# Weight parts split in two slots, key pages addressed in bytes, ScalarE's page loads spread over five slots

## The chip, the cores and the metric

One core of a Trainium2 chip runs the kernel; times are device microseconds from the run of that core. The core has five instruction streams: TensorE (PE in the profile), VectorE (DVE), ScalarE (ACT), GpSimd (POOL) and SyncE (SP). SP does nothing here but load registers, wait and issue DMAs. ScalarE issues DMAs too, from the same in-order stream that feeds its arithmetic. Each stream is written by hand and runs in order; they meet only at semaphores.

## The reference, cut to what matters

```python
q = einsum('bsd,ed->bse', x, Wq); k = ... Wk; v = ... Wv      # B 64, S 32, HID 512; 32 query heads, 8 key heads, D 128
q, k = rope(rmsnorm(q, q_norm_w), pos), rope(rmsnorm(k, k_norm_w), pos)
kc = k_cache[block_table]                                     # 64 pages of 32 keys; each batch element names 16 pages
vc = v_cache[block_table]
scores = q . concat(kc, k) * SCALE, masked by cache_seqlens
o = softmax(scores) . concat(vc, v)
x = x + einsum('bse,de->bsd', o, Wo)
x = x + small_session_network(x)                              # the second layer, about 60 us at the end
```

All matrix products are float32 products made of three passes: each operand is held as a high part (a rounded float32r) and a low part (the rest), and high x high, high x low and low x high are summed.

## The kernel before, in words

Batch elements are taken four at a time (a tile `t`, 16 of them, NT) and key heads two at a time (a pair `p`, 4 of them, NP), so there are 64 tiles `T` in order, pair by pair. For each tile the four batch elements `b` times the two key heads make 8 units (`UN`), called slots below, `u` = 0 to 7. In slot `u` TensorE makes the scores of unit `u`, turns the probabilities of `u-1`, multiplies `u-2` with the values, and does a piece of the projection of the next tile (`PROJ`) or of the output product of the tile before (`OUTP`). VectorE masks the scores and normalises; ScalarE takes the exponential and empties PSUM; GpSimd gathers the value pages and does the rotary sums. `pairs` unrolls tiles 0, 1, 14 and 15 of each pair and loops over tiles 2 to 13 two at a time; `ahead` is 2 within a pair, 1 in tile 14 and 0 in tile 15.

The keys lie in `kd`, a DRAM tensor of pages of 64 KB (128 rows of 512 bytes), made by the kernel: one chunk of 8 pages of the next pair is loaded into `KIN` in each even tile, split into parts by ScalarE (`kh`, slot 4) and VectorE (`kl`, slot 5), and stored from `KOUT` in the odd tile. For every tile each of the four batch elements needs 16 pages, each by its own DMA: `load_k` reads page numbers from `PAGE` into registers, and issues one DMA for each. SP issues those of b = 0, 2, 3 (48 in a tile), ScalarE those of b = 1 (16 in a tile, four in each of the slots 3 to 6). A load of b may start when the scores of b of the tile before are made (`t_s`).

At the change of a pair new weights come in. The projection's weights are 12 units of 128 x 512 (`UNITS`, third j = unit // 4), the output's 8 heads. Each is loaded by SP into a staging area (`STAGE` holds two; `KIN` takes heads 2 and 5; parts of `QU` take units 6, 7, 8, 11), its high part copied by ScalarE (`wh`, `woh`), its low part subtracted by VectorE or GpSimd (`wl`, `wol`), and only then may SP load the next into the same area (`split`, `wo_split` are those waits). Before, `UNITS_OF` and `HEADS` name the slot of both parts. The units are split in tiles 14 and 15 of the pair before, the heads in tile 1. TensorE waits for the low part of a unit in the piece of `PROJ` or `OUTP` that uses it.

In SP's `tile` the order is: pages of b = 3 (first eight), the table `TAB` and the input `XR` of a later tile, pages of b = 3 (last eight), the accumulator out, `KIN`, pages of b = 0 of the next tile (two halves), the accumulator in, pages of b = 2; at the pair's change the weight loads stand between these.

## Time and profile before

| | |
|---|---|
| median of 3 runs | 2470.31 us (2470.24 to 2471.07) |
| the profiled execution | 2470.88 us |
| its span, first to last instruction | 2468.7 us |
| TensorE busy | 2315.7 us, 94% of the span |
| VectorE, ScalarE, GpSimd busy | 1808.3, 1131.4 and 1108.8 us |
| chain that ended last | PE 43%, SP's issuing 30%, "issue" 14%, VectorE 6% |
| costliest lines of that chain | SP at line 344 (key page loads) 22.7%, TensorE's projection and output products 16.8% |
| DMA | 538.24 MB, mean 218 GB/s; the 16 DMA engines about 75% busy |

Busy time counts arithmetic only: an engine that issues DMAs or waits is not busy. "Issue" in the chain is time in which an engine's stream waited for nothing that the profile shows. The granted clock of TensorE was 0.978 of full speed over the span.

### The profile page before, as it was taken

What the parts mean: (1) busy time and instruction counts of PE and PEld (TensorE: products, weight loads), DVE (VectorE), ACT (ScalarE), POOL (GpSimd) and SP (SyncE); (2) the same over time, 40 slices, a digit from 0 to 9 for tenths busy, and PEclk for the clock granted to TensorE, in tenths of its full rate; (3) what the DMA queues carried; (4) which work ended last, traced back from release to release, by engine and by line L of the source; (5) the groups of instructions that cost most, each with busy time, mean ns of one, the idle gap of its engine ahead of it and who ended that gap; (6) DMA issues with size and microseconds to landing.
All of it is one profiled execution on the core that took longest, in us unless ns stands there. A gap on an engine that the chain in (4) does not pass through costs nothing.

```text
span 2468.7 us, 64386 instructions
## 1 busy us (share of the span) xinstructions
PE 2315.7 (94%) x15361; PEld 2080.8 (84%) x15361; DVE 1808.3 (73%) x5843; ACT 1131.4 (46%) x2725; POOL 1108.8 (45%) x1341
## 2 busy tenths in 40 slices
PE   2699999999899999999899999999998999999996
PEld 2589999989788999998788999888888999999982
DVE  7667777767776777777676777777777677777766
ACT  3244444444444444444444444444444444444445
POOL 5344454444453454444444445444445344444450
PEclk7799999999999999999999999999999999999999
DMA  8877777778776777777777777777777677777753
GB/s 252 276 222 212 215 230 218 211 210 237 234 235 205 216 222 220 214 215 229 239 221 224 208 217 232 218 208 218 230 238 238 189 215 211 212 207 212 217 169 126
DMA packets 723517, 538.24 MB, mean 218 GB/s; under 512 B 78704, under 2 KB 638080, under 8 KB 723200
## 3 DMA queue, kind: packets, MB, share of 16 engines
q1 hardware_dynamic: 538176, 330.11, 45.0%
q0 software_dynamic: 37408, 134.78, 18.0%
q10 hardware_dynamic: 147680, 70.84, 10.2%
q14 instruction: 200, 1.64, 0.2%
q8 instruction: 53, 0.87, 0.1%
HBM read 492.43 MB, written 47.19 MB: 219 GB/s over the span
## 4 chain that ended last, share of the span: by engine, by line
PE 43%; SPq 30%; issue 14%; DVE 6%; ACTq 2%; DMA 2%; ACT 2%; POOL 1%; DVEq 0%; POOLq 0%
SPq L344 23%; PE pF L1224 17%; PE pO L1316 9%; PE pS L1224 8%; PE pPT L1297 4%; SPq L340 4%; PE pO L1317 2%; ACTq L344 2%; PE pQ L1269 1%; DVE PB L945 1%; PE pPN L1298 1%; DVE QU L979 1%; SPq L396 1%; SPq L391 0%; DMA STAGE<-in_wqkv 0%
## 5 line engine op out<-in xcount | busy, mean ns | idle before, releaser
L750 ACT ACTIVATE PB<-PB,BIAS 128x544 f32<-128x544 f32 x512 | 384.3, 751 | 698.4 <-DVE BIAS L945 697.6
L945 DVE CUSTOM_DVE_ANT_0 PB<-pS,MASK 128x544 f32<-128x544 f32 x512 | 369.8, 722 | 354.3 <-PE pS L1224 350.0
L1316 PEld LDWEIGHTS pO<-PTS,VV 128*128 128x128 f32 x4096 | 532.0, 194 | 83.4 <-DVE OTL L928 48.7
L1316 PE MATMUL pO<-PTS,VV 128*128 128x128 f32 x4096 | 551.9, 278 | 36.9 <-DVE OTL L928 35.9
L612 POOL DMA_INDIRECT VV<-in_vc,IDXC x256 | 275.1, 1074 | 586.7 <-PE pO L1317 430.9
L1224 PE MATMUL pS<-KK,QTH 128*128 128x288 f32 (+1 forms) x2048 | 459.6, 314 | 2.1 <-DVE QTL L928 0.9
L633 POOL TENSOR_TENSOR RSTD<-RV,EXPO 128x4 f32<-128x4 f32 (+1 forms) x192 | 184.3, 960 | 561.8 <-DVE RV L983 561.8
L1224 PE MATMUL pF<-WH,XH 128*128 128x512 f32 x768 | 316.9, 413 | 58.3 <-DVE XL L928 18.3
L1297 PE MATMUL pPT<-IDENT,PB 128*128 128x128 f32 x2048 | 334.7, 286 | 0.0
L1224 PEld LDWEIGHTS pS<-KK,QTH 128*128 128x128 f32 x2048 | 324.4, 192 | 3.3 <-issue 3.0
L1224 PE MATMUL pF<-WH,XL 128*128 128x512 f32 x768 | 315.1, 410 | 0.0
L1224 PE MATMUL pF<-WL,XH 128*128 128x512 f32 x768 | 309.5, 403 | 0.0
L1224 PE MATMUL pS<-KK,QTL 128*128 128x288 f32 (+1 forms) x1024 | 299.3, 292 | 0.0
L734 ACT ACTIVATE PTS<-pPT 128x512 f32<-128x512 f32 x512 | 296.5, 579 | 0.3 <-PE pPN L1298 0.3
L1297 PEld LDWEIGHTS pPT<-IDENT,PB 128*128 128x128 f32 x2048 | 288.8, 209 | 0.2
L645 POOL TENSOR_TENSOR QU<-QU,TAB 128x512 f32<-128x512 f32 (+1 forms) x192 | 252.0, 1313 | 69.8 <-DVE QU L989 61.6
L960 DVE TENSOR_SCALAR PB<-PB,RS 128x544 f32<-128x544 f32 x512 | 262.6, 513 | 18.0
L734 ACT ACTIVATE OTH<-pO 128x128 fp32r<-128x128 f32 x512 | 140.2, 274 | 215.9 <-PE pO L1317 210.3
L1224 PE MATMUL pF<-WOH,OTH 128*128 128x512 f32 x512 | 215.6, 421 | 16.4 <-POOL WOL L655 15.7
L1224 PEld LDWEIGHTS pF<-WH,XH 128*128 128x128 f32 x768 | 146.4, 191 | 85.5 <-issue 19.9
L1224 PE MATMUL pF<-WOL,OTH 128*128 128x512 f32 x512 | 209.6, 409 | 0.0
L1224 PE MATMUL pF<-WOH,OTL 128*128 128x512 f32 x512 | 204.6, 400 | 0.0
(110 smaller groups left out, 3871.0 us busy)
## 6 DMA issues: line engine op xcount, KB each, us to landing
KK<-kd SPq DMA_DIRECT2D x3088, 64.0 KB
KK<-kd ACTq DMA_DIRECT2D x1008, 64.0 KB
ACC<-accd SPq DMA_DIRECT2D x64, 256.0 KB
accd<-ACC SPq DMA_DIRECT2D x64, 256.0 KB, 2.7
XR<-in_xT SPq DMA_DIRECT2D x63, 256.0 KB, 3.1
TAB<-tabd SPq DMA_DIRECT2D x63, 256.0 KB, 3.0
kd<-KOUT SPq DMA_DIRECT2D x26, 512.0 KB, 4.1
STAGE<-in_wqkv SPq DMA_DIRECT2D x13, 512.0 KB, 4.3
```

Of the source, the lines that this page charges most:

```text
L340: _, ids = nc.values_load_multi_w_load_instructions(row, engines=(e.engine,), min_val=0, max_val=PAGES - 1, skip_runtime_bounds_check_beca ...
L344: e.dma_start(KK[:, b, lo + i, :, :, :].rearrange("p h l k -> p (h l k)").bitcast(F32), kd[bass.ds(p * PAGES + page, 1)].rearrange("a d n ...
L612: nc.gpsimd.indirect_dma_start(out=VV[:, b, :, :].rearrange("p k c -> p (k c)"), out_offset=None, in_=vc, in_offset=bass.IndirectOffsetOnA ...
L633: nc.gpsimd.tensor_tensor(RSTD[:, h0:h0 + n], RV[:, h0:h0 + n], EXPO[:, 0:n], ALU.pow).then_inc(g_rstd, 1)
L645: nc.gpsimd.tensor_tensor(u, by_head(QN[:, cols], n), c, ALU.mult).then_inc(g_u, 1)
L734: return nc.scalar.activation(dst, src, ACT.Copy, **kw)
L750: nc.scalar.activation(PB[:, u % 2, :], PB[:, u % 2, :], ACT.Exp, bias=BIAS[:, u:u + 1], scale=-1.0, accum_out=RSUM[:, u:u + 1]).then_inc( ...
L945: nc.vector.tensor_tensor_reduce(out=PB[:, u % 2, :], in0=pSC, in1=MASK[:, u // 2 % 2, :], scale=-SCALE, scalar=3e38, op0=ALU.add, op1=ALU ...
L960: nc.vector.tensor_scalar(PB[:, u % 2, :], PB[:, u % 2, :], RS[:, u:u + 1], None, ALU.mult).then_inc(v_norm, 1)
L1224: last = mm(dst, a, b, start=(i == 0), stop=(i == total - 1))
L1297: turn(pPT[:, k * P:(k + 1) * P], PB4[:, u % 2, k, :], IDENT[:, :])
L1316: mm(pO[:, 0:P], VV[:, b, k, hk * D:(hk + 1) * D], PTS[:, u % 2, k, :], start=(k == 0), stop=False)
```

## The change

Three things are changed, and the order around them. First, a table `PLACE` is made at the start by four VectorE operations from `PAGE`: for every pair the byte offset of each page in `kd`. `load_k` reads these offsets and uses them as they are, on a view of `kd` and of the destination as bytes. Second, ScalarE loads its 16 pages in slots 3 to 7, as 4, 3, 3, 3 and 3. Third, high parts (`HIGH`, `HEADS_HIGH`) and low parts (`LOW`, `HEADS_LOW`) have slots of their own, the low parts mostly one slot after the high ones; which engine takes a low part changes for some; the loads of units 6 and 7 are made apart; on SP the second half of the pages of b = 3 comes before `TAB` and `XR`, and in tile 1 of a pair the load of head 5 too; SP's wait for head 5 ahead of `KIN` is gone; ScalarE's high parts come after its PSUM copies of the slot, and GpSimd's low parts before its rotary work.

```diff
+PAGE_BYTES = P * 4 * S * 4
...
+        PLACE = sb("PLACE", [B, NP * NPP], I32)
...
-        kd = nc.dram_tensor("kd", ((NP * CHUNKS + 2) * CHUNK, P, 4 * S), F32, kind="Internal").ap()
+        kd_tensor = nc.dram_tensor("kd", ((NP * CHUNKS + 2) * CHUNK, P, 4 * S), F32, kind="Internal")
+        kd = kd_tensor.ap()
+        kd_bytes = kd_tensor.reshape([(NP * CHUNKS + 2) * CHUNK * PAGE_BYTES // 4]).bitcast(U8).ap()
...
-        UNITS_OF = {1: [[], [], [0, 1], [], [], [2, 3], [], [4, 5]], 0: [[], [6, 7, 8], [9, 10, 11], [], [], [], [], []]}
-        ON_POOL = (1, 3, 5, 7, 10)
-        ON_DVE = (0, 2, 4, 6, 8, 9, 11)
-        HEADS = [[0, 1], [2], [3], [4], [5], [6], [7], []]
+        HIGH = {1: [[], [0, 1], [], [], [2, 3], [], [4, 5], [6]], 0: [[7, 8], [9, 10], [11], [], [], [], [], []]}
+        LOW = {1: [[], [], [0, 1], [], [], [2, 3], [], [4, 5]], 0: [[6], [7, 8], [9, 10], [11], [], [], [], []]}
+        ON_POOL = (1, 2, 3, 5, 7, 9)
+        ON_DVE = (0, 4, 6, 8, 10, 11)
+        HEADS_HIGH = [[0, 1], [2], [3, 4], [5], [], [6, 7], [], []]
+        HEADS_LOW = [[0, 1], [2], [3, 4], [], [5], [], [6, 7], []]
+        HEADS_POOL, HEADS_DVE = (1, 3, 4, 7), (0, 2, 5, 6)
...
-            row = bass.at_runtime_partition(PAGE[0:1, lo:hi], t * BT + b)
-            _, ids = nc.values_load_multi_w_load_instructions(
-                row, engines=(e.engine,), min_val=0, max_val=PAGES - 1,
+            row = bass.at_runtime_partition(PLACE[0:1, bass.ds(p * NPP + lo, hi - lo)], t * BT + b)
+            _, places = nc.values_load_multi_w_load_instructions(
+                row, engines=(e.engine,), min_val=0, max_val=(NP * PAGES - 1) * PAGE_BYTES,
                 skip_runtime_bounds_check_because="the DMA itself checks its address against kd")
-            for i, page in enumerate(ids):
-                e.dma_start(KK[:, b, lo + i, :, :, :].rearrange("p h l k -> p (h l k)").bitcast(F32),
-                            kd[bass.ds(p * PAGES + page, 1)].rearrange("a d n -> d (a n)")).then_inc(d_k[b], 16)
+            for i, at in enumerate(places):
+                e.dma_start(KK[:, b, lo + i, :, :, :].rearrange("p h l k -> p (h l k)").bitcast(U8),
+                            kd_bytes[bass.ds(at, PAGE_BYTES)].rearrange("(d n) -> d n", d=P)).then_inc(d_k[b], 16)
...
                     load_wo(p, 3)
-                if ahead or nxt:
-                    sp.wait_ge(g_rope, T * 3 + 3)
-                    load_tab(t + 1 if ahead else 0)
-                    ...
+                keys(p, T, t, 3, NPP // 2, NPP)
                 if known(t) == 1:
                     wo_split(sp, p, 2, s_step)
                     sp.sem_inc(s_step, 1)
                     load_wo_kin(p, 5)
-                keys(p, T, t, 3, NPP // 2, NPP)
+                if ahead or nxt:
+                    sp.wait_ge(g_rope, T * 3 + 3)
+                    load_tab(t + 1 if ahead else 0)
+                    ...
...
-                    if known(t) != 0:
-                        wo_split(sp, p, 5, s_step)
-                        sp.sem_inc(s_step, 1)
                     sp.dma_start(KIN[:, :], kT[bass.ds(c, 1)].rearrange("a d n -> d (a n)")).then_inc(d_kin[AHEAD - 1], 16)
...
                 if ahead == 1 and nxt:
-                    for k in (2, 3):
-                        split(sp, p + 1, k)
-                        sp.sem_inc(s_step, 1)
+                    sp.wait_ge(g_rope, T * 3 + 5)
+                    sp.sem_inc(s_step, 1)
+                    load_units(sp, p + 1, 6, 1, place(6).unsqueeze(1), d_w[0])
+                    split(sp, p + 1, 3)
+                    sp.sem_inc(s_step, 1)
                     load_units(sp, p + 1, 4, 2, STAGE[:, :, :], d_w[3])
...
-                    load_units(sp, p + 1, 6, 2, AREAS[0], d_w[0])
+                    load_units(sp, p + 1, 7, 1, place(7).unsqueeze(1), d_w[0])
...
-                        load_k(act, p1, t1, 1, (u - 3) * 4, (u - 2) * 4)
+                        lo, hi = ((0, 4), (4, 7), (7, 10), (10, 13), (13, 16))[u - 3]
+                        load_k(act, p1, t1, 1, lo, hi)
...
+            dve.wait_ge(d_page, 16)
+            for p in range(NP):
+                nc.vector.tensor_scalar(PLACE[:, p * NPP:(p + 1) * NPP], PAGE[:, :], float(PAGE_BYTES),
+                                        float(p * PAGES * PAGE_BYTES), ALU.mult, ALU.add).then_inc(v_place, 1)
```

How the rows of the built program move is shown at three places. The first is SP within the loop over tiles 2 to 13, at the loads of pages (ISA is a fused register operation; the name before the arrow is written, the one behind it read). Before:

```order
L340 TENSOR_LOAD PAGE
L344 ISA
L344 DMA KK<-kd 128x128
L344 ISA
L344 DMA KK<-kd 128x128
```

and now:

```order
L351 TENSOR_LOAD PLACE
L355 DMA KK<-kd 128x512 x8
```

The register operation ahead of each DMA is gone, and the tile's shape counts bytes. The second place is ScalarE in tile 1 of a pair, slots 2 and 3 (`WOH` is the high part of the output's weights, `QU<-pF` a copy of the projection). Before:

```order
L734 ACTIVATE PTS<-pPT 128x512 [waits t_pt]
L295 ISA
L734 ACTIVATE WOH<-STAGE 128x512 [waits d_w3]
L763 REGISTER_ALU
L734 ACTIVATE QU<-pF 128x512 [waits t_qkv]
...
L344 DMA KK<-kd 128x128
L734 ACTIVATE WOH<-STAGE 128x512 [waits d_w3]
```

and now:

```order
L746 ACTIVATE PTS<-pPT 128x512 [waits t_pt]
L305 ISA
L746 ACTIVATE WOH<-STAGE 128x512 [waits d_w3] x2
L775 REGISTER_ALU
L746 ACTIVATE QU<-pF 128x512 [waits t_qkv]
...
L355 DMA KK<-kd 128x512 x4
L746 ACTIVATE WOH<-KIN 128x512 [waits d_wk]
```

Heads 3 and 4 are now copied in slot 2, and slot 3 copies head 5. The third place is GpSimd at slot 6 of the same tile (`WOL` is the low part, the three rows on `QU` are the rotary work of the last third). Before:

```order
L645 TENSOR_TENSOR QU<-QU,TAB 128x512 [waits v_qn,d_tab]
L650 TENSOR_TENSOR QU<-QU 128x4x64 [waits v_v,g_u]
L651 TENSOR_TENSOR QU<-QU 128x4x64
L662 REGISTER_ALU
L655 TENSOR_TENSOR WOL<-STAGE,WOH 128x512 [waits a_woh]
```

and now:

```order
L667 TENSOR_TENSOR WOL<-STAGE,WOH 128x512 [waits a_woh]
L657 TENSOR_TENSOR QU<-QU,TAB 128x512 [waits v_qn,d_tab]
L662 TENSOR_TENSOR QU<-QU 128x4x64 [waits v_v,g_u]
L663 TENSOR_TENSOR QU<-QU 128x4x64
```

Head 7's low part, which was last of the slot, now stands ahead of the rotary work.

## Rows read from the trace of the kernel before

**Rows 1.** Busy us (x instructions) by engine in each stretch, clock, DMA share, GB/s
```profile
77.16:162.14 84.98, 69.70 (x433) 62.15 (x432) 53.79 (x173) 35.28 (x86) 37.20 (x44) 0.90 0.84 254
162.14:588.99 426.85, 421.35 (x2857) 385.99 (x2856) 316.33 (x1051) 197.14 (x487) 192.95 (x240) 0.99 0.74 216
588.99:750.02 161.03, 145.55 (x953) 130.24 (x952) 115.34 (x362) 75.78 (x183) 76.87 (x91) 0.98 0.77 229
750.02:1170.35 420.33, 419.27 (x2857) 384.11 (x2856) 317.21 (x1051) 197.31 (x487) 193.12 (x239) 1.00 0.75 220
1170.35:1332.85 162.50, 147.83 (x953) 132.52 (x952) 115.66 (x362) 75.67 (x183) 77.22 (x91) 0.96 0.77 228
1332.85:1758.85 426.00, 421.98 (x2857) 385.61 (x2856) 315.35 (x1051) 196.97 (x487) 192.68 (x240) 1.00 0.74 218
1758.85:1919.41 160.56, 147.16 (x953) 131.72 (x952) 114.76 (x362) 75.55 (x183) 76.97 (x90) 0.97 0.77 232
1919.41:2338.18 418.77, 418.51 (x2857) 384.00 (x2857) 313.64 (x1045) 194.80 (x481) 191.91 (x241) 1.00 0.72 211
2338.18:2468.70 130.52, 106.10 (x598) 70.94 (x596) 87.47 (x260) 61.37 (x126) 34.14 (x41) 0.98 0.49 151
959.22:994.08 34.86, 34.86 (x239) 32.02 (x238) 26.80 (x89) 16.76 (x42) 16.31 (x21) 1.00 0.72 211
...
1289.36:1332.85 43.49, 37.64 (x239) 33.24 (x239) 29.63 (x92) 20.15 (x49) 21.93 (x26) 0.96 0.73 219
```

**Rows 2.** Chain of waits on SP, 1027 to 1034: start, us, what
```profile
1027.24 0.04 SPq L344
...
1027.32 0.03 SPq L344
...
1027.38 0.33 SPq L344
...
1027.76 0.04 SPq L344
...
1029.46 3.85 issue
```

**Rows 3.** Timeline of SP, one TAB load of an even tile and the next
```profile
966.09 0.33 SPq L381 DMA_DIRECT2D TAB<-tabd  x1
...
1038.83 0.33 SPq L381 DMA_DIRECT2D TAB<-tabd  x1
```

**Rows 4.** Timeline of ScalarE in tile 12 of pair 0, its longest wait
```profile
539.27 0.63 ACT L734 ACTIVATE KOUT<-KIN 128x512 fp32r<-128x512 f32 x1 [7.77 <-DMA KIN<-in_kT]
```

**Rows 5.** Timelines in tile 14 of pair 1: SP, ScalarE, GpSimd
```profile
1193.48 0.38 SPq L335 DMA_DIRECT2D STAGE<-in_wqkv  x1
...
1199.30 1.15 ACT L734 ACTIVATE WH<-STAGE 128x512 fp32r<-128x512 f32 x2 [5.61 <-DMA STAGE<-in_wqkv]
...
1193.21 0.92 POOL L651 TENSOR_TENSOR QU<-QU 128x256 f32<-128x256 f32 x1
```

**Rows 6.** Timelines in tile 1 of pair 2: VectorE, TensorE, GpSimd, TensorE
```profile
1306.36 0.69 DVE L928 TENSOR_TENSOR WOL<-STAGE,WOH 128x512 fp32r<-128x512 f32 x1 [2.04 <-ACT WOH L734]
...
1310.02 1.16 PE L1316 MATMUL pO<-PTS,VV 128*128 128x128 f32 x8 [1.51 <-DVE OTL L928]
...
1325.05 1.28 POOL L655 TENSOR_TENSOR WOL<-STAGE,WOH 128x512 fp32r<-128x512 f32 x1
...
1326.47 0.68 PE L1224 MATMUL pF<-WOH,OTH 128*128 128x512 f32 x1 [3.92 <-POOL WOL L655]
```

**Rows 7.** Timelines in the first tile: SP, then VectorE
```profile
92.78 0.64 SPq L381 DMA_DIRECT2D TAB<-tabd  x1
...
94.76 3.97 SPq L344 DMA_DIRECT2D KK<-kd  x8
...
99.94 0.97 DVE L999 TENSOR_TENSOR QU<-QU,TAB 128x256 f32<-128x256 f32 x1 [7.12 <-DMA TAB<-tabd]
```

**Rows 8.** Line 335, loads of projection weights, issue to landing
```profile
DMA to landing us min/median/max: 3.7/4.2/5.9
```

More of the change, by code:

```diff
@@ L8 @@
 F32, F32R = mybir.dt.float32, mybir.dt.float32r
-I32, U32 = mybir.dt.int32, mybir.dt.uint32
+I32, U32, U8 = mybir.dt.int32, mybir.dt.uint32, mybir.dt.uint8
 ALU = mybir.AluOpType
@@ L175, in cond_resid_kernel @@
             sem("v_" + n) for n in ("kl", "pn", "max", "norm", "otl", "rs", "ss", "var", "qn", "v"))
-        v_qtl, v_xl, v_wl, v_wol, v_op, v_mask, v_idx, v_angle, v_tabs, v_own = (
-            sem("v_" + n) for n in ("qtl", "xl", "wl", "wol", "op", "mask", "idx", "angle", "tabs", "own"))
+        v_qtl, v_xl, v_wl, v_wol, v_op, v_mask, v_idx, v_angle, v_tabs, v_own, v_place = (
+            sem("v_" + n) for n in ("qtl", "xl", "wl", "wol", "op", "mask", "idx", "angle", "tabs", "own", "place"))
         g_rstd, g_u, g_rope, g_new, g_kl, g_wl, g_wol = (
@@ L275, in landed @@
             elif k in (6, 7):
-                e.wait_ge(d_w[0], (p + 2) * 16)
+                e.wait_ge(d_w[0], (p * 2 + (k - 5)) * 16)
             else:
@@ L297, in wo_split @@
         def wo_split(e, p, hmax, step=None):
-            e.wait_ge(v_wol, p * REP + (hmax // 2 + 1))
+            e.wait_ge(v_wol, p * REP + sum(h <= hmax for h in HEADS_DVE))
             if hmax:
@@ L303, in wo_split @@
                     e.sem_inc(step, 1)
-                e.wait_ge(g_wol, p * REP + (hmax + 1) // 2)
+                e.wait_ge(g_wol, p * REP + sum(h <= hmax for h in HEADS_POOL))
         def by_head(ap, n):
@@ L431, in _ @@
             load_wo(0, 0)
-            sp.wait_ge(d_page, 16)
+            sp.wait_ge(v_place, NP)
             sp.wait_ge(d_kd, AHEAD * 16)
@@ L484, in tile @@
                     load_wo(p, 3)
+                keys(p, T, t, 3, NPP // 2, NPP)
+                if known(t) == 1:
+                    wo_split(sp, p, 2, s_step)
+                    sp.sem_inc(s_step, 1)
+                    load_wo_kin(p, 5)
                 if ahead or nxt:
@@ L707, in tile @@
                         session_weights(range(u, u + 1) if u < 4 else range(2 * u - 4, 2 * u - 2))
+                    if ahead <= 1 and nxt:
+                        for k in LOW[ahead][u]:
+                            if k in ON_POOL:
+                                wl(p + 1, k)
+                    if known(t) == 1:
+                        for h in HEADS_LOW[u]:
+                            if h in HEADS_POOL:
+                                wol(p, h)
                     if ahead or nxt:
@@ L712, in tile @@
                             rope(T + 1, j)
-                    if ahead <= 1 and nxt:
-                        for k in UNITS_OF[ahead][u]:
-                            if k in ON_POOL:
-                                wl(p + 1, k)
-                    if known(t) == 1:
-                        for h in HEADS[u]:
-                            if h % 2:
-                                wol(p, h)
             def after(T):
@@ L841, in tile @@
                         pt(T, u - 1)
-                    if 3 <= u < 7 and (ahead or nxt):
+                    if u >= 3 and (ahead or nxt):
                         if u == 3 and not ahead:
@@ L850, in tile @@
                         p1, t1 = (p, t + 1) if ahead else (p + 1, 0)
-                        load_k(act, p1, t1, 1, (u - 3) * 4, (u - 2) * 4)
-                    if ahead <= 1 and nxt:
-                        for k in UNITS_OF[ahead][u]:
-                            wh(p + 1, k)
+                        lo, hi = ((0, 4), (4, 7), (7, 10), (10, 13), (13, 16))[u - 3]
+                        load_k(act, p1, t1, 1, lo, hi)
                     if u == 4 and par == 0 and c is not None:
@@ L860, in tile @@
                             act.wait_ge(t_op, T)
-                        for h in HEADS[u]:
+                        for h in HEADS_HIGH[u]:
                             woh(p, h)
@@ L865, in tile @@
                             projected(T + 1, j, 1 - par, p=None if ahead else p + 1)
+                    if ahead <= 1 and nxt:
+                        for k in HIGH[ahead][u]:
+                            wh(p + 1, k)
+                    if ahead or nxt:
                         for j in thirds("turn", u):
@@ L1121, in tile @@
                     if known(t) == 1:
-                        for h in HEADS[u]:
-                            if h % 2 == 0:
+                        for h in HEADS_LOW[u]:
+                            if h in HEADS_DVE:
                                 wol(p, h)
                     if ahead <= 1 and nxt:
-                        for k in UNITS_OF[ahead][u]:
+                        for k in LOW[ahead][u]:
                             if k in ON_DVE:
@@ L1130, in tile @@
                         for j in thirds("squares", u):
+                            if ahead == 0 and j == 1:
+                                split(dve, p + 1, 11)
                             squares(T + 1, j)
```

6 lines of the change are left out of this document (1 added, 5 removed).

## The prediction

> **What bounds the kernel now.** I read the stretches first, cut where the first exponential of a tile starts, because every tile holds the same TensorE work. A tile within a pair takes 34.86 us with TensorE busy for all of it [rows 1]: there TensorE is the bound, and nothing the change does can make such a tile shorter. Twelve tiles of that kind are 418.3 us, four 139.4, two 69.7. What the stretches take beyond is what can be won:
>
> - the first two tiles: 84.98, so 15.3 over;
> - the loops over tiles 2 to 13: 426.85, 420.33, 426.00 and 418.77 for pairs 0 to 3, so 8.5, 2.0, 7.7 and 0.5 over, together 18.6;
> - the three changes of pair (tiles 14, 15, 0, 1): 161.03, 162.50 and 160.56, so 21.6, 23.1 and 21.1 over, together 65.8 [rows 1].
>
> That is 99.7 us; the rest of the span is full tiles, the time ahead of the first tile, and the end.
>
> Then I asked which wait ends last in each. In the loops the chain of waits is SP's. One page costs SP 0.52 us: from one register operation to the next, 1027.24 to 1027.76 [rows 2]. An SP pass over two tiles has 96 pages, 50 us of its time. The whole pass, one `TAB` load to the same load two tiles on, is 72.74 us [rows 3], and it holds one branch with 3.85 us behind it [rows 2]. TensorE's two tiles are 69.7. So SP falls about 3 us behind in such a pass, until something of it comes too late: in tile 12 of pair 0 ScalarE waits 7.77 us for `KIN`, a load that SP came to too late [rows 4]. In pair 3 there is no `KIN` and no store, SP's pass is shorter, and only 0.5 us are lost over twelve tiles [rows 1]. This is the best evidence that the 18.6 are SP's.
>
> At a change of pair the same late SP meets the weights. In tile 14 of pair 1 SP issues the load of units 2 and 3 at 1193.48, and ScalarE stands 5.61 us for it with its exponential queued behind [rows 5]. In tile 1 another kind of stall shows: VectorE waits 2.04 us for ScalarE's high part of a head in the same slot, all its masking queued behind, and TensorE waits 1.51 us two steps later; and in slot 7 GpSimd starts the low part of head 7 only at 1325.05, behind the rotary work, while TensorE stands 3.92 us [rows 6]. That tile takes 43.49 us, 8.6 over [rows 1].
>
> **The change part by part.**
>
> *Byte offsets.* The register operation ahead of each page DMA goes; the move and the DMA stay. From 1027.24 to 1027.32 is 0.08 us [rows 2]. 96 pages: 8.0 us less per pass, so 72.7 becomes 64.7, 5 us under TensorE's 69.7, branch included. SP then waits for TensorE, not the reverse, and the late `KIN` goes. The bounds: 0 if the move grows by as much, 8.0 if nothing else changes. What a DMA with byte elements costs to issue is not in this trace; it moves the same rows of 512 bytes. The nearest rows are 0.33 us for a page [rows 2] and 0.38 for weights [rows 5]; at 0.38 the pass would be 69.5 and just hold. I take 0.33. The Trainium skill speaks against a gain here: its page "DMA: Bandwidth & Descriptors", section "Issuing engines are not separate DMA queues", says that the time a sequencer spends on starting a DMA is usually small beside the DMA itself. By that rule the loops would keep their 18.6 us. The trace disagrees: 50 of SP's 72.7 us are that time [rows 2, 3], while the DMA engines are 74 to 77% busy [rows 1]. Loops: minus 18 (0 to 18.6).
>
> *The loads within SP's queue.* `TAB` and `XR` move behind eight pages, 3.97 us before and 3.3 now. In the loops that is covered: SP runs 8 us a pass earlier. The wait for head 5 ahead of `KIN` costs nothing visible. At the start it isn't covered: `TAB` goes out at 92.78 and VectorE already stands 7.12 us for it, at 99.94 [rows 7]. Behind eight more pages (3.97 us [rows 7], less 0.7) and one register load it goes out 3 to 4 us later; ahead of it, SP's page loads between the tables are shorter, 32 pages by 0.08, which may give 2 back. Net plus 2 in the first tile (minus 1 to plus 4). The four VectorE operations on 64 x 16 numbers come while VectorE waits for the first weights: nothing.
>
> *Split slots at tile 1.* Heads 3 and 4 are high in slot 2 and low on GpSimd in slot 2; head 5 high in slot 3, low in slot 4; 6 and 7 high in slot 5, low in slot 6. VectorE has no low part in slot 3, where it waited 2.04. GpSimd takes head 7 ahead of the rotary work, in slot 6: TensorE uses it in slot 7, so the 3.92 goes. What is queued behind GpSimd's low part is the rotary sum of the last third, 1.3 us later; TensorE turns it one slot on, which hides it. ScalarE's slots get shorter: three pages by 0.44 instead of four by 0.52, 0.8 us, and slot 7 takes 1.3 us of pages, where it had none. Of 8.6 us I keep 1.3. Tile 1 of the first pair has the same stalls: 7 of the 15.3 at the start go.
>
> *Split slots at tiles 14 and 15.* Units 2 and 3 are now wanted a slot earlier (4), but SP loads them earlier too: their area is free after the low parts in slot 2, about 12 us into the tile, and with 4.2 to 5.9 us of landing [rows 8] they are there at 18. The 5.61 goes. The new weak place is units 4 and 5. Both low parts before them (2 and 3) are on GpSimd, behind its rotary work, which ends at 1194.13, 23.8 us into the tile [rows 5]. Two low parts at 1.28 us [rows 6] make 26.4, the load lands at 31.0 to 32.7. ScalarE was free for its slot-5 weights at 1199.30 less 5.61, 23.3 us into the tile [rows 5]; one slot later, 4.4, it asks for units 4 and 5 at 27.7 and stands 3 to 5 us. Some 1.5 of it is ScalarE's usual idle time; I count 3, and 1 for what follows. In tile 15 units 7 to 11 are asked for a slot or more after they can land; VectorE's low part of unit 11 in slot 3, its fullest, costs 0.7; I count 1.5. Tile 0 has nothing of this and keeps 0.7. So of some 22 us per change 4 + 1.5 + 0.7 + 1.3 = 7.5 stay, 22.5 for three. Minus 43 (bounds: 0 stays, minus 65.8; half stays, minus 33).
>
> *The sum*, against the profiled execution's own 2470.88: minus 18 (loops), minus 43 (changes), minus 7 plus 2 (start) is minus 66: 2404.9. That execution is 0.6 us above the median of the runs, 2470.31; I give 2405 for a median.
>
> **The rivals.**
>
> *The weight chains stay* (0.18). SP is freed and the loops' 18 go, but at the changes each new weight waits for low part, load and landing in turn, and ScalarE stands again: more waits like that at units 4 and 5, each with a stretch of slower clock behind it (0.96 to 0.98 granted over the changes, 1.00 in a full tile [rows 1]). For it speaks that the chain of load, high, low, load has no slack at units 4 and 5; against it, that tile 1's two stalls are of order alone. With half of the 65.8 left: 2470.9 - 18 - 33 - 5 = 2415; with three quarters, 2431.
>
> *The issue is not shortened* (0.07). If the move takes the register operation's 0.08, SP still drifts: the loops keep 18.6, SP comes late to tile 14, and only tile 1 and the start gain: 3 x 7 for tile 1, 3 x 3 for tiles 14 and 15, 5 at the start, 2470.9 - 35 = 2436. The section of the Trainium skill named above would give the same, since by it SP's issuing is no price at all.
>
> *Slower: the byte DMA is dearer to issue* (0.04). SP is at its limit, so every 0.01 us per page above 0.52 falls on all 96 pages of 32 passes: 31 us. The gains elsewhere, about 48, are spent at 0.54 us per page, an issue of 0.46. At 0.50 it would be 0.58 per page, 184 us, 2607. Against it: the rows moved and their length are the same, and weights of four times the row length take 0.38 [rows 5].
>
> *All goes* (0.09): 2470.9 - 99.7 = 2371, or up to 2385 if only the start keeps its loss.
>
> **How the numbers follow.** The forecast has 0.62, with a range of its own of 2386 to 2418: tiles 14 and 15 may keep 2 to 9 us per change, the start moves by 3. The range of 8 in 10 reaches into the first rival and the last: 2383 to 2434. About 0.2% is what a measurement can tell from no change. Slower by over 0.2%: 0.04; within: 0.02; faster: 0.94.
>
> **What would show it.** Right: one page every 0.44 us on SP; no register operation there; the four loop stretches all within 1 us of 418.3; ScalarE's 7.77 us wait for `KIN` gone; SP waiting for the scores of slots 5 and 7; tile 1 of a pair at 36 us; in tile 14 a wait of ScalarE for units 4 and 5. Wrong: a page DMA above 0.38 us, which fills SP again; SP's waits for GpSimd's low parts in tile 14 holding the pages of b = 2 so long that scores wait for keys; or stalls of the old size at tiles 14 and 15.

## The result: 1.0% faster, a good third of the forecast

| | before | changed |
|---|---|---|
| median of the runs | 2470.69 us (2470.24 to 2472.55) | 2445.46 us (2443.50 to 2447.56) |
| ratio to before | | 0.9897, 95% interval 0.9879 to 0.9914 |
| span of the profiled execution | 2468.7 us | 2441.5 us |

The forecast was 2405 us, in a range from 2383 to 2434. The change is faster, by 25 us instead of 66, and lies outside the range. The same cuts as in [rows 1], at the first exponential of a tile, show where the difference is; the last three rows are one tile out of a loop, tile 1 of pair 2 and tile 1 of pair 3. Columns are as in [rows 1].

```profile
76.89:158.31 81.42, 68.39 (x435) 61.03 (x434) 55.22 (x173) 35.24 (x86) 38.02 (x44) 0.91 0.85 256
158.31:582.75 424.44, 422.26 (x2857) 384.83 (x2856) 319.37 (x1051) 199.27 (x486) 195.10 (x240) 1.00 0.76 221
582.75:737.68 154.93, 145.54 (x959) 130.17 (x957) 116.48 (x361) 76.07 (x183) 78.48 (x90) 0.99 0.80 237
737.68:1161.42 423.74, 421.24 (x2851) 383.98 (x2852) 319.60 (x1051) 199.12 (x486) 194.90 (x240) 1.00 0.75 219
1161.42:1314.50 153.08, 144.81 (x959) 130.45 (x957) 117.46 (x361) 75.95 (x182) 78.79 (x90) 0.99 0.80 237
1314.50:1738.73 424.23, 421.51 (x2853) 383.97 (x2852) 319.02 (x1051) 198.90 (x487) 195.52 (x240) 1.00 0.75 220
1738.73:1889.48 150.75, 143.57 (x954) 127.73 (x953) 116.66 (x361) 75.86 (x182) 79.24 (x90) 1.00 0.80 238
1889.48:2311.96 422.48, 421.72 (x2858) 384.81 (x2857) 316.65 (x1045) 195.75 (x480) 192.50 (x240) 1.00 0.71 210
1055.67:1091.02 35.35, 35.35 (x241) 32.30 (x240) 26.48 (x88) 16.36 (x40) 16.04 (x20) 1.00 0.77 222
1271.03:1314.50 43.47, 38.49 (x245) 34.44 (x243) 31.21 (x92) 20.14 (x48) 22.49 (x25) 0.96 0.77 229
1850.29:1889.48 39.19, 36.52 (x240) 31.94 (x239) 31.78 (x92) 20.04 (x48) 22.59 (x25) 1.00 0.81 242
```

The windows of the change from pair 1 to pair 2, tiles 14, 15 and 0 (tile 1 is the row 1271.03:1314.50 above):

```profile
1161.42:1200.31 38.89, 35.99 (x239) 31.91 (x238) 30.03 (x91) 20.35 (x49) 21.42 (x24) 1.00 0.79 230
1200.31:1235.50 35.19, 35.18 (x240) 32.07 (x239) 29.61 (x92) 18.61 (x45) 19.08 (x22) 1.00 0.91 272
1235.50:1271.03 35.53, 35.14 (x240) 32.02 (x239) 26.61 (x89) 16.85 (x42) 15.81 (x19) 1.00 0.75 222
```

Two things stand out. All four loop stretches are now nearly equally long, but at 422.5 to 424.4 us, not at 418.3: SP's drift is gone, and yet **a tile of a loop takes 35.3 us in the mean (35.35 in the one shown) instead of 34.86**. The loops together went from 1691.95 to 1694.89 where minus 18 was forecast. And the three changes of pair give 25.3 us (484.09 to 458.76) instead of 43, of which tile 1 is the worst: it stays 9.7 us over a full tile in pair 1, 8.6 in pair 2 and 4.3 in pair 3. In pair 2 it takes 43.47 us, where it took 43.49 before [rows 1].

**A full tile.** Timelines of ScalarE, TensorE and VectorE in slot 7 of a tile in pair 1 of the changed kernel, from the slot's exponential to the next tile's:

```profile
1086.26 0.75 ACT L762 ACTIVATE PB<-PB,BIAS 128x544 f32<-128x544 f32 x1 [1.24 <-DVE BIAS L959]
...
1087.14 1.34 ACTq L355 DMA_DIRECT2D KK<-kd  x3
1088.69 0.63 ACT L746 ACTIVATE XH<-XR 128x512 fp32r<-128x512 f32 x1 [1.11 <-issue]
...
1088.86 0.28 PE L1247 MATMUL pS<-KK,QTL 128*128 128x256 f32 x1
...
1089.35 0.69 DVE L942 TENSOR_TENSOR XL<-XR,XH 128x512 fp32r<-128x512 f32 x1 [0.91 <-issue]
1090.25 0.73 DVE L959 CUSTOM_DVE_ANT_0 PB<-pS,MASK 128x544 f32<-128x544 f32 x1 [0.21 <-issue]
...
1091.02 0.75 ACT L762 ACTIVATE PB<-PB,BIAS 128x544 f32<-128x544 f32 x1 [1.51 <-DVE BIAS L959]
```

ScalarE issues three pages and only then copies `XH<-XR`, the high part of the next input, 2.43 us after its exponential. VectorE stands idle for it (0.91), makes the low part `XL`, and only behind that masks the next tile's first scores, which TensorE had finished at 1089.14. The next exponential comes 4.76 us after the last.

**Tile 1.** The chain that ended last in slot 7 of tile 1 of pair 2, in the changed kernel (start, length, what; "DVEq L209" are register and branch instructions of VectorE at the end of the loop over pairs):

```profile
1306.42 1.17 ACTq L355
...
1307.79 0.64 ACT XH L746
...
1308.45 0.05 DVE XL L942
...
1308.54 0.06 DVEq L209
1308.60 4.46 issue
1313.06 0.04 DVEq L209
```

Behind the branch back to the loop's start VectorE does nothing for 4.46 us, and waits for nothing. ScalarE's timeline has its `OTH<-pO` at 1313.68 with 5.26 us of "issue" ahead of it. In that slot 9.91 us pass. Pair 3, which isn't reached over this branch, takes 4.46 us for the same slot. From 1308.60 to 1313.06 the profile's table of DMA queues has packets of the kind "instruction", which load code. It doesn't say for which engine (queue and kind, packets, MB, share of the 16 engines):

```profile
q8 instruction: 1, 0.02, 2.3%
q14 instruction: 3, 0.02, 1.3%
```

### The profile page after: what moved, and what is told of

It is laid out like the page before. It is cut to its first block, busy times and chain, and to the rows that moved or that the text cites. A ratio compares the mean times of both kernels' runs of the same rounds, so it can differ in the third digit from the quotient of the medians.

```text
span 2441.5 us, 60483 instructions
## 1 busy us (share of the span) xinstructions
PE 2312.0 (95%) x15361; PEld 2071.1 (85%) x15361; DVE 1826.6 (75%) x5844; ACT 1138.7 (47%) x2725; POOL 1125.3 (46%) x1344
## 4 chain that ended last, share of the span: by engine, by line
PE 74%; DVE 8%; SPq 5%; issue 5%; ACTq 3%; ACT 2%; DMA 2%; POOL 0%; DVEq 0%; POOLq 0%
PE pF L1247 30%; PE pO L1339 15%; PE pS L1247 13%; PE pPT L1320 8%; PE pO L1340 4%; SPq L355 4%; ACTq L355 2%; PE pQ L1292 2%; PE pPN L1321 2%; DVE PB L959 1%; ACTq L351 1%; DVE XL L942 1%; ACT XH L746 1%; DMA STAGE<-in_wo 1%; SPq L351 1%
## 5 line engine op out<-in xcount | busy, mean ns | idle before, releaser
L1339 PEld LDWEIGHTS pO<-PTS,VV 128*128 128x128 f32 x4096 | 525.9, 191 | 65.0 <-DVE OTL L942 30.6
L1339 PE MATMUL pO<-PTS,VV 128*128 128x128 f32 x4096 | 543.9, 276 | 24.0 <-DVE OTL L942 22.9
L1247 PEld LDWEIGHTS pS<-KK,QTH 128*128 128x128 f32 x2048 | 322.1, 191 | 14.2 <-issue 9.8
L974 DVE TENSOR_SCALAR PB<-PB,RS 128x544 f32<-128x544 f32 x512 | 279.7, 546 | 18.0
```

The source lines that it names most:

```text
L974: nc.vector.tensor_scalar(PB[:, u % 2, :], PB[:, u % 2, :], RS[:, u:u + 1], None, ALU.mult).then_inc(v_norm, 1)
L1247: last = mm(dst, a, b, start=(i == 0), stop=(i == total - 1))
L1339: mm(pO[:, 0:P], VV[:, b, k, hk * D:(hk + 1) * D], PTS[:, u % 2, k, :], start=(k == 0), stop=False)
```

## The experiments

Times are medians of 4 to 12 runs, ratios those to the kernel before with their 95% intervals. The kernel before was run beside each group, with medians from 2473.23 to 2474.6 us, where it had 2470.69 beside the changed kernel. So differences from the changed kernel's 2445.46 us are 2 to 4 us larger by the ratios than by the medians.

| kernel | median us | ratio |
|---|---|---|
| a_four: changed, ScalarE's pages in four slots | 2422.15 | 0.9790 [0.9774, 0.9806] |
| a_xhfirst: changed, `XH` ahead of slot 7's pages | 2419.58 | 0.9778 [0.9762, 0.9794] |
| b_five: before, pages over five slots | 2481.36 | 1.0028 [1.0016, 1.0040] |
| b_bytes: before, byte addresses | 2442.68 | 0.9873 [0.9855, 0.9891] |
| a_sched: a_four without byte addresses | 2484.41 | 1.0040 [1.0026, 1.0054] |
| a_sched_tab: a_sched, `TAB` early | 2454.55 | 0.9921 [0.9907, 0.9934] |
| a_four_tab: a_four, `TAB` early | 2416.05 | 0.9766 [0.9753, 0.9780] |
| a_four_unroll: a_four, pair loop written out | 2398.97 | 0.9697 [0.9684, 0.9711] |
| a_unroll: changed, pair loop written out | 2421.77 | 0.9792 [0.9775, 0.9808] |
| b_unroll: before, pair loop written out | 2451.07 | 0.9903 [0.9888, 0.9918] |
| b_bytes_unroll: b_bytes, pair loop written out | 2432.18 | 0.9830 [0.9816, 0.9843] |
| a_four_wol: a_four, head 7's low part on VectorE | 2421.55 | 0.9786 [0.9770, 0.9802] |
| best1: a_xhfirst, written out, head 7 on VectorE | 2399.87 | 0.9702 [0.9689, 0.9716] |
| best2: a_four_tab, pair loop written out | 2398.70 | 0.9699 [0.9682, 0.9715] |

### ScalarE's order in slot 7

**a_four**, the changed kernel with

```
-                    if u >= 3 and (ahead or nxt):
+                    if 3 <= u < 7 and (ahead or nxt):
...
-                        lo, hi = ((0, 4), (4, 7), (7, 10), (10, 13), (13, 16))[u - 3]
-                        load_k(act, p1, t1, 1, lo, hi)
+                        load_k(act, p1, t1, 1, (u - 3) * 4, (u - 2) * 4)
```

> The changed kernel with ScalarE's page loads of b = 1 back in slots 3 to 6, four to a slot, and nothing in slot 7. Theory A (order on ScalarE): in the changed kernel the three page issues of slot 7 (1.32 us together) stand ahead of the copy XH<-XR; XL<-XR,XH on VectorE is late by as much, the masked scores behind it too, and a loop tile takes 35.35 us instead of 34.86. Then here XH starts 1.23 us after slot 7's exponential as before, a loop tile takes 34.8 to 34.9 us, pairs' loop stretches 418 to 419 instead of 424, and the total falls by about 58 x 0.45 = 26 us, to 2414 to 2426 us. Theory B (the 0.5 us comes from SP's new order or from pages that are issued earlier): tiles stay at 35.3 us and the time at 2440 to 2448.

Measured: 2422.15 us, 23 us less than the changed kernel (26 by the ratios, 24 by the spans of the profiled executions). ScalarE in slot 7 of a tile of pair 1 of a_four:

```profile
1074.96 0.75 ACT L762 ACTIVATE PB<-PB,BIAS 128x544 f32<-128x544 f32 x1 [1.23 <-DVE BIAS L958]
...
1076.18 0.62 ACT L746 ACTIVATE XH<-XR 128x512 fp32r<-128x512 f32 x1
...
1078.85 0.75 ACT L762 ACTIVATE PB<-PB,BIAS 128x544 f32<-128x544 f32 x1 [1.52 <-DVE BIAS L958]
```

`XH` starts 1.22 us after the exponential and the next exponential 3.89 us after it. The loop stretches are 418.51, 420.00, 420.52 and 418.27 us. Theory A stands, theory B falls.

**b_five**, the kernel before with the same lines the other way round:

```
-                    if 3 <= u < 7 and (ahead or nxt):
+                    if u >= 3 and (ahead or nxt):
...
-                        load_k(act, p1, t1, 1, (u - 3) * 4, (u - 2) * 4)
+                        lo, hi = ((0, 4), (4, 7), (7, 10), (10, 13), (13, 16))[u - 3]
+                        load_k(act, p1, t1, 1, lo, hi)
```

> The kernel before with one part of the change: ScalarE's pages over slots 3 to 7 as 4, 3, 3, 3, 3. Theory A: XH<-XR is late by 1.5 us (three issues of 0.52), each full tile is 0.5 us longer where SP's pass does not set the pace (pairs 1 and 3, some 26 tiles) and up to 0.5 where it does: 2480 to 2500 us. Theory B: XH late costs nothing, 2465 to 2474.

Measured: 2481.36 us, 0.28% slower than before. The loops:

```profile
163.38:589.46 426.08, 422.62 (x2859) 385.42 (x2858) 319.39 (x1051) 198.70 (x486) 194.72 (x240) 1.00 0.73 215
752.54:1178.37 425.83, 422.32 (x2859) 385.31 (x2858) 319.61 (x1051) 198.90 (x487) 195.68 (x240) 1.00 0.74 218
...
1928.45:2353.97 425.52, 422.16 (x2859) 385.20 (x2859) 315.35 (x1045) 195.34 (x481) 192.86 (x241) 1.00 0.71 208
```

Against [rows 1] pair 1 grows by 5.5 us and pair 3 by 6.8, pair 0 not at all, since SP's pass already set its length. The five slots alone make the kernel slower; what they cost shows only where nothing else is slower.

**a_xhfirst**, the changed kernel with one call moved (and taken out at the end of the slot):

```
+                    if u == 7 and (ahead >= 2 or nxt):
+                        xh(T + 2)
                     if u >= 3 and (ahead or nxt):
```

> The changed kernel, five slots kept, with XH<-XR issued ahead of slot 7's three pages on ScalarE instead of behind them. Theory A: XL and the masked scores are on time again, but now OTH<-pO stands behind the pages (needed 1.9 us after the exponential, possible at about 3.2), so OTL and what PE makes of it are late instead: part comes back, 2422 to 2440 us. Rival A2: any page issue in slot 7 costs the same wherever it stands: 2443 to 2448. Theory B (SP's order or the pages' traffic): 2443 to 2448 and tiles of 35.3 us with XH on time.

Measured: 2419.58 us, better than expected. I had taken `OTH<-pO`, now behind the pages, for as urgent as `XH`. It starts 0.9 us later than in a_four (2.96 us after the exponential, a_four 2.09), and the next exponential only 0.06 us later (3.95 against 3.89); the loops take 418.4, 419.2, 419.4 and 418.2 us. So it isn't the issues in slot 7 that cost, it's the one instruction that stood behind them: rival A2 falls, and the line's place is worth 26 us.

### What each part is worth

**b_bytes**, the kernel before with `PLACE`, `kd_bytes` and the new `load_k`, and nothing else of the change; the core of it:

```
-                            kd[bass.ds(p * PAGES + page, 1)].rearrange("a d n -> d (a n)")).then_inc(d_k[b], 16)
+                            kd_bytes[bass.ds(at, PAGE_BYTES)].rearrange("(d n) -> d n", d=P)).then_inc(d_k[b], 16)
```

> The kernel before with one part of the change: page addresses in bytes from the table PLACE. Theory A: SP's page cycle goes from 0.52 to 0.44 us and its pass of two tiles from 72.7 below 69.7, so the loops of pairs 0 and 2 fall from 426.9 and 426.0 to about 418.3 and a sum of 18 to 19 us goes; the waits at the changes of pair that hang on SP shrink a little: 2440 to 2454 us. Rival: byte transfers are dearer on the queue or the engines: 2465 or more.

Measured: 2442.68 us, 31 us less than before, where the whole change gave 25 (the two intervals just overlap). Its loops:

```profile
160.68:579.22 418.54, 418.54 (x2857) 384.08 (x2856) 317.94 (x1051) 198.21 (x487) 193.84 (x241) 1.00 0.76 221
736.53:1155.08 418.55, 418.55 (x2857) 384.09 (x2856) 318.04 (x1051) 198.13 (x487) 193.78 (x239) 1.00 0.76 223
1312.58:1731.08 418.50, 418.50 (x2857) 384.08 (x2856) 317.82 (x1051) 198.39 (x486) 193.74 (x239) 1.00 0.75 223
1887.15:2305.41 418.26, 418.26 (x2857) 384.07 (x2857) 314.87 (x1045) 195.59 (x481) 192.17 (x241) 1.00 0.71 209
```

That is 1673.85 us against 1691.95, minus 18.1; the other 13 come at the changes of pair, where SP is on time. Tile 14 is the plainest: 38.0, 38.2 and 38.3 us in the three changes with the weights' old slots, against 38.9, 42.6 and 41.1 before and 38.9 to 39.1 in the changed kernel. ScalarE's wait of 5.61 us there [rows 5] goes by SP being on time, not by the new slots: its longest wait for such a load is 0.7 us in b_bytes.

The loops gain by two things. A page of SP takes 0.05 us less. And behind the branch of its inner loop SP stood 2.4 to 3.9 us in the kernel before, and stands 0.2 us in b_bytes and in the changed kernel. The packets that load code in the loop of pair 1, before and changed:

```profile
q14 instruction: 32, 0.26, 0.2%
...
q14 instruction: 5, 0.04, 0.0%
```

**a_sched**, a_four with that edit taken back (`kd[bass.ds(p * PAGES + page, 1)]` again).

> The four-slot kernel with page numbers in units of pages again, as in the kernel before: what is left of the change is the schedule of the weights' parts and SP's new order. Theory A: the loops of pairs 0 and 2 are SP's again at about 426 us and the changes of pair keep most of their gain: 2440 to 2456 us. Rival: without the faster page issue SP is as late at the changes as before, and the schedule alone gives next to nothing: 2460 to 2474.

Measured: 2484.41 us, slower than before, which neither side expected. The loops of pairs 0 to 2 take 431.7, 434.4 and 432.1 us. **a_sched_tab** moves SP's block back:

```
+                if ahead or nxt:
+                    sp.wait_ge(g_rope, T * 3 + 3)
+                    load_tab(t + 1 if ahead else 0)
...
                 keys(p, T, t, 3, NPP // 2, NPP)
```

> The schedule-only kernel (pages numbered by the page, 2484 us) with SP's loads of TAB and XR back ahead of the second half of b = 3's pages. Theory: with the dear page issue SP is in arrears, and TAB behind eight more pages is late for the rotation (TAB issued 11 to 18 us into the tile, against 1 to 6 in the kernel before), which made the loops 432 to 434 us instead of 426; here they are 426 again (420 in pair 1), and the changes keep their gain: 2450 to 2466 us. Rival: the loops grow by the schedule itself, by what ScalarE and GpSimd do: 2478 to 2486.

Measured: 2454.55 us, 30 us less, loops at 423.0, 423.9 and 423.6. In a_sched `TAB` went out at

```profile
837.05 0.34 SPq L391 DMA_DIRECT2D TAB<-tabd  x1
```

17.8 us into a tile that began at 819.27 and took 39.8 us. The theory stands: while SP is in arrears, `TAB` behind eight more pages is late for the rotation. **a_four_tab** makes the same move in a_four.

> The four-slot kernel with SP's loads of TAB and XR back ahead of the second half of b = 3's pages, where the kernel before has them. Theory: with the shorter page issue SP waits for PE in every full tile, so its order costs and gives nothing in the loops (418 to 420.5 us as now); only the first tile changes, where TAB behind eight pages is late: 1.5 to 2 us less there, 2418 to 2421 us. Rival: the new order is what frees SP, and the loops grow to 422 or more with the old one: 2435 or more.

Measured: 2416.05 us, 6 us under a_four with intervals that just overlap, and spans of the profiled executions 0.5 us apart (2417.7 and 2417.2). Tiles 0 and 1 of the first pair are 4.3 us shorter (40.43 and 37.01 against 42.67 and 39.03), and the changes of pair 3.7 us longer, because w_o's loads now stand behind `TAB`. So the new order of loads gives nothing with the fast page issue (it may cost a few us), and costs 30 us without it. The parts don't add up one by one: the schedule with the old order is worth 19 us alone (a_sched_tab), the bytes 31, both 57.

### The branch back over a pair

**a_four_unroll**, a_four with

```
-            with e.Fori(0, NP - 1) as p:
+            for p in range(NP - 1):
```

> The four-slot kernel with the outer loop over the pairs (Fori, three passes) written out three times, so that no engine branches back over a whole pair. Theory C: at the back edge ScalarE and VectorE have to load code: in the four-slot kernel nothing is seen of them for 2.6 and 2.8 us behind the branch, and slot 7 of tile 1 takes 7.62 and 7.87 us where pair 3, which has no back edge, takes 3.43. Without the edges both slots fall to about 3.5, some 8.6 us together: 2410 to 2417 us. Rival: the three times longer program loads its code with stalls of its own in other places, or the slot is long for another reason (w_o's low parts): 2419 to 2430.

Measured: 2398.97 us, 23 less than a_four, more than expected. Its windows, the start, the four loops and the three changes:

```profile
76.89:157.58 80.69, 67.76 (x433) 61.12 (x432) 55.49 (x173) 35.22 (x86) 37.99 (x43) 0.91 0.86 259
157.58:575.83 418.25, 418.25 (x2857) 384.32 (x2856) 318.57 (x1051) 198.49 (x487) 192.42 (x241) 1.00 0.78 224
720.63:1138.89 418.26, 418.26 (x2857) 384.28 (x2857) 318.07 (x1051) 198.56 (x486) 192.74 (x241) 1.00 0.77 224
1284.32:1702.57 418.25, 418.25 (x2857) 384.31 (x2857) 317.71 (x1051) 198.72 (x486) 196.55 (x241) 1.00 0.77 224
1848.38:2266.63 418.25, 418.25 (x2857) 384.30 (x2857) 314.88 (x1045) 195.26 (x480) 193.16 (x241) 1.00 0.72 211
575.83:720.63 144.80, 141.25 (x954) 128.08 (x953) 117.82 (x361) 75.60 (x182) 78.34 (x91) 1.00 0.83 247
1138.89:1284.32 145.43, 141.44 (x954) 128.12 (x953) 118.03 (x361) 75.72 (x182) 78.67 (x91) 1.00 0.83 246
1702.57:1848.38 145.81, 141.51 (x954) 128.04 (x953) 117.39 (x361) 75.43 (x182) 78.62 (x91) 1.00 0.83 247
```

Slot 7 of tile 1 falls from 7.62 and 7.87 us to 3.43 in both pairs, 8.6 together, just as theory C has it, and where the slot of pair 2 in the kernel before and in a_four holds nine and eight packets that load code, it holds none here. The rest of the gain by the profiles, some 11 us, is spread: 4.3 in the loops, 2.4 in the rest of the tiles 1, 3.0 in tiles 15 and 0, 2.0 up to tile 2. What makes those I haven't taken apart.

**a_unroll**, the same edit in the changed kernel as it is.

> The changed kernel as it is (five slots, XH behind the pages) with the outer loop over the pairs written out. Theory C: slot 7 of tile 1 takes 10.63 and 9.91 us in the changed kernel where pair 3 takes 4.46; without back edges it takes about 4.5 three times (11.6 us less), and with what else writing out gave the four-slot kernel beside slot 7 (23.2 - 8.6 = 14.6 us by the medians, 11 by the profiles) the time is 2445.5 - 11.6 - 11 to 15 = 2419 to 2423 us, while full tiles stay at 35.35 us. Rival: slot 7 is long for ScalarE's pages there: it stays above 8 us, and 2428 or more.

Measured: 2421.77 us. Slot 7 of tile 1 is 4.31 us in all three pairs (10.63, 9.91 and 4.46 before the edit), while the loops stay at 422.5, 423.6, 421.8 and 422.4 us. The branch is the cause in the changed kernel too, and it's separate from the order in slot 7: each edit gives its 23 to 24 us, with or without the other (2445.5, 2422.2, 2421.8, 2399.0).

**b_unroll**, the same edit in the kernel before.

> The kernel before with the outer loop over the pairs written out, as in the four-slot kernel where it gave 23 us. Theory E: in the kernel before the loading of code at the back edge (nothing seen of ScalarE and VectorE for 2.6 and 3.4 us) lies beside PE's wait for w_o's low parts, and what it adds to slot 7 of tile 1 is 8.27 - 7.02 = 1.3 us in each of two pairs; with the other small gains of the unrolled kernel at the first tiles 4 to 9 us: 2464 to 2470 us. Rival: the edges cost the kernel before as much as the changed one: 2448 to 2456.

Measured: 2451.07 us. The total missed and fell where the rival had it, but not for the rival's reason. The changes of pair, which theory E was about, give only 4.1 us (484.09 to 479.99) where a_four's gave 14.2, and slot 7 of tile 1 isn't shorter (7.79, 9.38 and 8.04 us against 8.27, 8.27 and 7.02). The gain came in the loops, 1691.95 to 1675.73: SP's pages still take three instructions and 0.52 us each, but SP executes 11,660 instructions instead of 11,958. From `TAB` to `TAB` its passes in pairs 0 to 2 are 0.5 to 1.5 us shorter in the mean, and still 0.7 us or more over TensorE's two tiles. That this is the reason is argued, not shown.

**b_bytes_unroll**

> The kernel before with byte addresses and the outer loop written out. If the weights' schedule is worth at the changes of pair what four-slot against bytes-only showed (2442.7 - 2422.2 = 20.5 us) plus what the back edges hid of it (8.6 us in slot 7 of the four-slot kernel, 2 to 3 of them visible here), this stands 25 to 32 us above the unrolled four-slot kernel's 2399.0: 2424 to 2436 us. Rival: the unrolling gives all its 23 us here too: 2417 to 2422.

Measured: 2432.18 us, 33 us above a_four_unroll, the schedule's worth once the branches are gone (20.5 with them).

### Low parts on GpSimd

In slot 6 of tile 1 (6.22 to 6.27 us in all pairs of a_four, about 4.5 in a full tile) VectorE's multiplication by `RS` takes four times its usual 0.50 us. Timelines of VectorE and of GpSimd, a_four, pair 2:

```profile
1287.88 1.99 DVE L973 TENSOR_SCALAR PB<-PB,RS 128x544 f32<-128x544 f32 x1
...
1288.27 1.29 POOL L667 TENSOR_TENSOR WOL<-STAGE,WOH 128x512 fp32r<-128x512 f32 x1
```

**a_four_wol** gives head 7 to VectorE and head 5 to GpSimd:

```
-        HEADS_POOL, HEADS_DVE = (1, 3, 4, 7), (0, 2, 5, 6)
+        HEADS_POOL, HEADS_DVE = (1, 3, 4, 5), (0, 2, 6, 7)
```

> The four-slot kernel with the low part of w_o's head 7 (slot 6 of tile 1) on VectorE and head 5's (slot 4) on GpSimd instead. Theory D: slot 6 of tile 1 takes 6.26 us in all four pairs because VectorE's PB<-PB,RS takes 1.99 us there instead of 0.50: it ends 0.3 us after GpSimd's WOL<-STAGE,WOH, which runs beside it. With no WOL on GpSimd in that slot PB<-PB,RS takes 0.50 again, VectorE has 0.69 us more to do, and slot 6 takes 4.6 to 5.3 us: 4 x 1.2 = 4 to 6 us less, 2415 to 2419 us. Rival: the slot is long by the number of low parts, whoever makes them: 6.2 us or more, 2421 to 2426.

Measured: 2421.55 us, no different from a_four. The mechanism is as theory D has it (the multiplication there takes 0.59 us, slot 6 5.46), but slot 4, where GpSimd now has head 5, takes 5.40 to 6.31 us instead of 4.2 to 4.3. The stall moved with the low part of GpSimd.

### The combinations

**best1**

> XH ahead of slot 7's pages (2419.6 us measured), the pair loop written out, and w_o's head 7 on VectorE with head 5 on GpSimd. If the three gains add up: 2419.6 - 8.6 - 5 = about 2406, 2400 to 2412 us. If writing out the loop costs stalls elsewhere: 2415 or more.

Measured: 2399.87 us. **best2**

> Four slots, the pair loop written out (2399.0 us), and SP's loads of TAB and XR ahead of the second half of b = 3's pages. With TAB early tiles 0 and 1 of the first pair were 4.3 us shorter (40.43 + 37.01 against 42.67 + 39.03), and slot 5 of the later tiles 1 was 0.6 to 1.8 us longer each for w_o's late load. Sum with the first two tiles of the unrolled kernel (43.60 + 37.09): 3 us less at the start, 3 us more at the changes: 2396 to 2401. Rival: the late w_o costs more than that without the back edges to hide it: 2402 to 2406.

Measured: 2398.70 us. Both are a_four_unroll again within what can be told. The fastest kernels of this study stand at 2399 us, 3.0% under the kernel before and 1.9% under the changed one.

## Why the prediction was wrong

**The step that failed first: "nothing the change does can make such a tile shorter", and slot 7 that "takes 1.3 us of pages, where it had none".** The first is true, and I drew from it that a full tile can only stay. I wrote down ScalarE's 1.3 us in that slot and priced them at nothing, with no reason given. What I should have asked is what stands behind it in ScalarE's queue in that slot: `XH`, which VectorE needs ahead of the next tile's mask. The order is plain in the code, `load_k` above, `xh(T + 2)` last. The loops' term was minus 18 and came out as plus 2.9; 21 us of the miss of 39 (by the spans) lie here. a_four, a_xhfirst and b_five show it three ways. ScalarE's own busy share, 46% of the span, says nothing of it.

**The second: tile 1, "Of 8.6 us I keep 1.3".** The waits I took out did go: no wait of TensorE for `WOL` in slot 7, none of VectorE in slot 3 [rows 6]. But behind TensorE's 3.92 us another loss lay hidden. In the kernel before, ScalarE's and VectorE's streams stood for code at the same branch, 2.6 and 3.4 us to the next instruction behind it, while TensorE stood for `WOL` and then had that head's work to do. With the wait gone the branch was next in line. b_unroll and a_four_unroll together show it: the edit takes 4.1 us from the changes of the one and 14.2 from those of the other. Of three tiles 1 I kept 3.9 us and 22.6 stayed, 18.7 of the miss. The branch isn't all of it. In a_unroll, where it's gone, the three still stand 3.2, 3.2 and 2.5 us over, 8.8 together. The largest piece of that is slot 6, 6.2 us in each against 4.3 in a full tile: I had moved head 7's low part there on GpSimd, had asked what GpSimd's own queue would lose by it, and hadn't asked what VectorE loses beside it.

The other steps, by the changed kernel's trace:

- *Byte offsets*, minus 18: right in sum (b_bytes 18.1), not in its working. A page of SP takes 0.47 us, not 0.44: the register operation went, but the issue itself grew from 0.33 to 0.38. That was the middle case of my bounds ("the pass would be 69.5 and just hold"), and the sum there was loose: 96 pages by 0.08 us are 7.7 us, not 8.0, which makes that pass 69.9, not 69.5. It held with room, because the pages gave 0.05 us each and because of what I had counted as fixed: the 3.85 us behind SP's branch [rows 2] are now 0.2. The pass of 72.74 us that I read [rows 3] was not a typical one either: those of pair 1 run from 70.8 to 73.6, and 3.85 is the longest stand behind the branch in that pair (2.4 the shortest). Luck had a part in this term.
- *SP's waits* turned round as forecast. Waits of SP in the changed kernel (us in total, times, longest):

```profile
SPq L473 <- PE pS L1247: 172.9, 47, 5.4
```

  In its timelines, ScalarE's `KOUT` of tile 12 in pair 0 has lost the 7.77 us for `KIN` [rows 4], and SP's `TAB` in the first tile goes out 3.4 us later than in [rows 7] (forecast 3 to 4):

```profile
532.31 0.64 ACT L746 ACTIVATE KOUT<-KIN 128x512 fp32r<-128x512 f32 x1 [1.25 <-issue]
...
96.19 0.42 SPq L392 DMA_DIRECT2D TAB<-tabd  x1
```

- *The start*, minus 7 plus 2: minus 3.6. The plus 2 for `TAB` in the first tile is right by a_four against a_four_tab, 2.2.
- *Tile 14*, 4 us stay: 4.0 stay (38.89 against 34.86), and by another cause. ScalarE doesn't wait for units 4 and 5 (first row). The longest piece is slot 5, 6.48 us against 4.74 in a full tile, where GpSimd makes both low parts of units 2 and 3, and VectorE's work beside them stretches (0.50 and 0.68 us are usual). The other 2.3 us, in slots 4, 6 and 7, I haven't taken apart. That the 5.61 us would go was right; b_bytes shows that the byte offsets alone do it.

```profile
1192.29 1.15 ACT L746 ACTIVATE WH<-STAGE 128x512 fp32r<-128x512 f32 x2 [1.02 <-issue]
...
1184.34 3.00 POOL L667 TENSOR_TENSOR WL<-STAGE,WH 128x512 fp32r<-128x512 f32 x2
...
1184.84 1.35 DVE L974 TENSOR_SCALAR PB<-PB,RS 128x544 f32<-128x544 f32 x1
1186.11 1.79 DVE L942 TENSOR_TENSOR KOUT<-KIN,KOUT 128x512 fp32r<-128x512 f32 x1
```

- *Tiles 15 and 0*, 1.5 and 0.7: 0.3 and 0.7 in the change shown.
- Two of the rivals' sums are loose as well: with only the start's loss kept, 2470.9 less 84.4 is 2386.5, not 2385; and 0.02 us on 3072 pages are 61 us, more than the 48 that were to be spent there. Neither changes the account.

With the order repaired and the branch taken out, the sum comes close: a_four_unroll has its loops at 1673.01 us (minus 18.9, forecast minus 18), its changes at 436.04 (minus 48, forecast minus 43) and its start at 80.69 (minus 4.3, forecast minus 5), and takes 2399.0 us where 2404.9 was worked out. Part of that is luck. Writing the loop out also took 11 us outside slot 7, for which the prediction had no term, and the tiles 1 are still 2.0, 2.6 and 3.0 us over a full tile, 7.6 together where 3.9 was kept. None of the rivals was what happened: the weight chains did shorten, and the issue did. The range covered terms I had listed that might be smaller; both failures were costs I hadn't listed.

The rule in the section "Issuing engines are not separate DMA queues" of the Trainium skill's page "DMA: Bandwidth & Descriptors" (the time to start a DMA is usually small beside the DMA) was weighed against the trace, and b_bytes settles it for this kernel: 0.05 us less for each of 96 pages in a pass, the shorter stand behind the branch, and what follows from both, are 31 us.

## What to carry to other kernels

When work is moved into an idle stretch of an engine, price the instruction that stands right behind it in that engine's queue and who waits for that, not the engine's busy share; issued one place later the same work was free here, and the place was worth 26 us. When a wait is taken out, look at what the other engines do during it: here two of them were waiting for code behind a branch. And an order of loads that was tried together with a faster issue should be tried without it too, since it gave nothing with it and cost 30 us without.
